# Halves of transposes around a sum, later modulation loads, and index conversions on another engine

**Trace summary.** The page is one execution under the profiler, slowest core; times in us unless marked ns, Lnnn a source line. Parts: engine busy times, 40 slices in busy tenths (PEclk is TensorE's granted clock), DMA queues, the critical chain, the costliest instruction groups (busy, mean ns, idle before and its releaser), DMA issues.

```text
span 1051.8 us, 12874 instructions
## 1 busy us (share of the span) xinstructions
PE 943.4 (90%) x4364; PEld 435.4 (41%) x4364; DVE 602.9 (57%) x1375; ACT 414.1 (39%) x627; POOL 185.0 (18%) x156
## 2 busy tenths in 40 slices
PE   5777569877898979999898899999999999999998
PEld 1233334333343434444444444444444444444443
DVE  5896999975888953335878876322222432222312
ACT  3482857483665633224552532222222421222200
POOL 3130202053565632012211200110000100000000
PEclk8889698998999999999999999999999999999999
DMA  8659356410000031124235214222000112000011
GB/s 272 180 139 309 75 177 202 117 55 26 21 30 20 20 120 61 44 97 121 58 102 160 40 41 160 81 79 82 0 0 1 61 41 100 0 0 0 1 41 41
DMA packets 33738, 83.44 MB, mean 79 GB/s; under 512 B 2848, under 2 KB 2976, under 8 KB 30624
## 3 DMA queue, kind: packets, MB, share of 16 engines
q1 hardware_dynamic: 32544, 74.54, 21.4%
q0 software_dynamic: 1152, 8.39, 4.3%
HBM read 64.04 MB, written 18.87 MB: 79 GB/s over the span
## 4 chain that ended last, share of the span: by engine, by line
PE 65%; DVE 18%; issue 6%; ACT 6%; POOL 2%; DMA 2%; SPq 1%; DVEq 0%; ACTq 0%; POOLq 0%
PE ps L1191 28%; PE ps L1225 22%; PE ps L1158 6%; DVE hid L854 3%; PE ps L1180 3%; DVE R L876 2%; PE ps L1203 2%; PE ps L1146 2%; DVE st L770 1%; DMA xa<-x_dram 1%; DVE hd L885 1%; ACT R L578 1%; ACT h L517 1%; DVE xa L865 1%; POOL work L434 1%
## 5 line engine op out<-in xcount | busy, mean ns | idle before, releaser
L1191 PE MATMUL ps<-h,w_all 128*128 128x512 f16 x1920 | 424.8, 383 | 18.8 <-DVE hd L885 16.3
L1191 PEld LDWEIGHTS ps<-h,w_all 128*128 (+1 forms) x1920 | 188.6, 99 | 252.3 <-issue 19.9
L1225 PE MATMUL ps<-w_all,hid 128*128 128x512 f16 x1056 | 231.1, 381 | 4.7 <-DVE w_all L1075 4.7
L1225 PEld LDWEIGHTS ps<-w_all,hid 128*128 128x128 f16 x1056 | 103.5, 98 | 129.6 <-DVE w_all L1075 5.2
L885 DVE SCALAR_TENSOR_TENSOR hd<-ps,col,sg 128x512 f32<-128x512 f32 x80 | 59.8, 748 | 154.7 <-ACT sg L539 154.7
L539 ACT ACTIVATE sg<-ps,col 128x512 f32<-128x512 f32 x80 | 54.6, 682 | 181.8 <-PE ps L1191 181.2
L910 DVE SCALAR_TENSOR_TENSOR hd<-ps,col,gbB 128x512 f32<-128x512 f32 x32 | 24.0, 751 | 148.4 <-PE ps L1225 148.1
L1180 PE MATMUL ps<-hid,w_all 128*128 128x512 f16 x352 | 90.8, 422 | 12.1 <-DVE hid L854 11.1
L554 ACT ACTIVATE hid<-hd 128x512 f16<-128x512 f32 (+1 forms) x88 | 55.0, 628 | 112.9 <-DVE hd L885 99.6
L1158 PE MATMUL ps<-WQ,work 128*128 128x512 f16 x384 | 89.7, 396 | 7.0 <-POOL work L434 7.0
L434 POOL TENSOR_TENSOR h<-h,h 128x512 f16<-128x512 f32 x32 | 37.4, 1188 | 306.2 <-ACT h L524 306.2
(11 more groups left out here) (115 smaller groups left out, 786.3 us busy)
## 6 DMA issues: line engine op xcount, KB each, us to landing
R<-x_dram SPq DMA_DIRECT2D x16, 1024.0 KB, 6.9
xa<-x_dram SPq DMA_DIRECT2D x14, 1024.0 KB, 6.1
hid<-idx_dram SPq DMA_DIRECT2D x44, 256.0 KB, 5.6
R<-bias_dram POOLq DMA_DIRECT2D x8, 1024.0 KB, 8.3
out_dram<-R SPq DMA_DIRECT2D x32, 256.0 KB, 2.2
x_dram<-R SPq DMA_DIRECT2D x7, 1024.0 KB, 5.1
w_all<-wmod_dram SPq DMA_DIRECT2D x6, 1024.0 KB, 13.2
h<-idx_dram SPq DMA_DIRECT2D x11, 256.0 KB, 2.6
```

Of the source, the lines that this page charges most:

```text
L1191: ins = nc.tensor.matmul(bank(GU[2 * s + t]), W[wp][:, bass.ds(at, P)], h2[hp][:, s, k], start=(k == 0 and i == 0), stop=(k == K - 1 and i ...
L1225: ins = nc.tensor.matmul(bank(QY[par]), hid[hp][:, bass.ds(at, P)], W[wp][:, w_at:w_at + BLK], start=(j == 0 and i == 0), stop=(j == J - 1 ...
```

**Starting point.**

| what | value |
| --- | --- |
| time, median of 3 runs | 1054.35 us (1053.17 to 1059.23) |
| profiled execution's own time, and its span | 1054.04 us, 1051.8 us |
| PE, DVE, ACT, POOL busy | 943.4, 602.9, 414.1, 185.0 us |
| projection (L1158) of blocks 1, 2 and 3 starts at | 81.34, 131.00, 172.41 us |
| first FFN matmul (L1191) starts at | 256.16 us |
| one conversion of an index chunk | 1.14 us on ACT (L561), 2.86 to 3.31 us on POOL (L428) |
| `summed_out` of one chunk on ACT (L569) | 2.40 us |

**Computes.**

```python
mod = (_silu(c) @ wmod).reshape(2, 6, 1, -1)      # sa, ca, ga, sb, cb, gb
ga, gb = sign(ga) * max(|ga|, 0.25), sign(gb) * max(|gb|, 0.25)
h = layernorm(x) * (1 + ca) + sa                  # x is (2, 2048, 512)
q = relu(rope_rotate(h @ W_Q))
a = group_norm(tanh(q + hh_b), gn_weight, gn_bias)         # 32 groups per row
x = x + ga * swapaxes(a, -2, -1).reshape(2, 2048, 512)
h = layernorm(x) * (1 + cb) + sb
g, u = h @ lut[gate_idx].T, h @ lut[up_idx].T     # 1376 outputs; lut has 16 entries
x = x + gb * ((silu(g) * u) @ lut[down_idx].T)
```

**Change tried.** Three things are moved, and none is added or removed. In attention blocks 0 to 2 the sum of chunk w+2 goes between the two halves of the next rows' transposes on PE, and on ACT the conversion of chunk w+5 and the copy-out of chunk w+2 go between the two halves of the affine steps. The three loads of the FFN modulation weights (1 MB each), issued together in block 0, are issued in block 1 (one) and block 2 (two). The conversions of chunks 19, 20 and 21 go from POOL to ACT; 17 and 18 stay on POOL.

```diff
+        POOL_IDX = (AHEAD * NB + 1, AHEAD * NB + 2)
+        def idx_converted(eng, w):
+            if w in POOL_IDX:
+                eng.wait_ge(idx16_late, POOL_IDX.index(w) + 1)
+            else:
+                reach(eng, idx16_ready, w + 1 - (len(POOL_IDX) if w > POOL_IDX[-1] else 0))
...
@@ sync
-                if q == 0:
-                    for s in (SB, CB, GB):
-                        load_mod(s)
+                for s in ((), (SB,), (CB, GB), ())[q]:
+                    load_mod(s)
...
@@ gpsimd
             half_idx(w + 2, 0)
             split_lo(LN_B[0], h2[0][:, 0], h2[1][:, 0])
-            half_idx(w + 3, 1)
-            half_idx(w + 4, 0)
-            split_lo(LN_B[1], h2[0][:, 1], h2[1][:, 1], (0,))
-            half_idx(w + 5, 1)
-            split_lo(LN_B[1], h2[0][:, 1], h2[1][:, 1], (1,))
+            split_lo(LN_B[1], h2[0][:, 1], h2[1][:, 1])
...
@@ scalar, attention block
                 if not last:
-                    affine(q + 1, CA, SA, 0, hq[0], lambda: act.wait_ge(q_ready, A * q + A))
+                    affine(q + 1, CA, SA, 0, hq[0], lambda: act.wait_ge(q_ready, A * q + A), halves=(0,))
                     half_idx(w + 5, 1)
+                    summed_out(w + 2, 0)
+                    affine(q + 1, CA, SA, 0, hq[0], lambda: None, halves=(1,))
...
@@ scalar, after the last attention block
             norm(LN_B[1], xb)
+            half_idx(w + 3, 1)
             summed_out(w, 0)
             affine(LN_B[0], CB, SB, 0, h2[0][:, 0], lambda: None, halves=(1,))
+            half_idx(w + 4, 0)
             summed_out(w + 1, 1)
             affine(LN_B[1], CB, SB, 0, h2[0][:, 1], lambda: None, halves=(0,))
+            half_idx(w + 5, 1)
             summed_out(w + 2, 0)
...
@@ tensor, attention block
                 else:
-                    transpose_x(q + 1, q)
+                    transpose_x(q + 1, q, halves=(0,))
                 sum_chunk(w + 2, 0)
+                if not last:
+                    transpose_x(q + 1, q, halves=(1,))
```

More of the change, by code:

```diff
@@ L228, in build @@
         SELECT_AFTER = [u * 7 // 4 for u in range(NCH - SUMMED)]
-        ACT_IDX = AHEAD * NB + 1
+        POOL_IDX = (AHEAD * NB + 1, AHEAD * NB + 2)
[4 more added lines that the diff above has]
+                reach(eng, idx16_ready, w + 1 - (len(POOL_IDX) if w > POOL_IDX[-1] else 0))
         LN_A = [0, 1, 2, 3, 8, 9, 10, 11]
@@ L255, in load_idx @@
                 if isinstance(w, int) and w < SUMMED:
[L256 to L259, removed]
+                    if w > 1:
+                        idx_converted(sp, w - 2)
                     for d in range(2):
@@ L341, in _ @@
             sp.wait_ge(lo_ready, K * (LN_B[1] + 1))
-            sp.wait_ge(idx16_late, SUMMED - ACT_IDX)
+            sp.wait_ge(idx16_ready, SUMMED - len(POOL_IDX))
             for w in (SUMMED, SUMMED + 1):
@@ L633, in attn_block @@
                     copy_mod(2, (SB, CB, GB))
-                summed_out(w + 2, 0)
+                    summed_out(w + 2, 0)
                 if not last:
@@ L847, in masks_free @@
                 reach(dve, w_sum, w - 1)
[L848 to L851, removed]
+                idx_converted(dve, w)
             def entry_mask(par, v_):
```

**After the run.** The kernel needs nearly the same time, 0.39% less.

The changed kernel takes 1051.54 us (median of 13 runs, 1047.65 to 1054.26); the kernel before took 1055.09 us in the 13 runs beside it (1051.83 to 1059.23). The ratio is 0.9961, 95% interval 0.9945 to 0.9977. That is about 4 us faster, under half a per cent; 1039.5 us was forecast, so most of the gain is missing.

A forecast was written before the change was run, and what follows sets the result against it. Ahead of the first FFN matmul the chain of waits was taken to run mostly through DVE, not PE. Loads -7.5, halves -3 and conversions -4 made about -14.5 us: 1054.35 to about 1040; predicted 1039.5 us, between 1034.5 and 1045.5.

The forecast's parts named there:

- The modulation loads, -7.5 us: Block 1: without 3 MB of loads in front, the next rows arrive in time and DVE's 7.80 us idle goes: -7.5 us.
- The half-sentence that one load in block 1 is too small to delay the next rows: Blocks 1 and 2: one load in block 1 and two in block 2 are small enough not to delay the next rows.
- The halves, -3 us: Attention blocks 0 to 2: a sum fits into PE's 8.26 us gap between transposes; about 1 us a block, -3 us.
- PE isn't the limit: Around the split transposes: DVE waits only 0.51 us before the next masks, so only about 1 us a block was counted.
- The conversions, -4 us: Before the first FFN matmul: conversions on ACT end masks of chunks 19 to 21 some 10 us earlier; 4 us counted.
- the 10 us: Masks of chunks 19 to 21 end some 10 us earlier, with conversions on ACT at 1.14 us each.
- ACT did become the limit: Three conversions (3.4 us) go before ACT's affine steps and copy-outs, the last sums wait; of 10 us, 4 counted.
- The stretch ahead of the first projection, 0 us: From the start to block 0's projection: no difference forecast, 0 us.

**Why the prediction was wrong.**

The main cause of the small gain: splitting the transposes around a sum shortened PE's wait where it did no harm and opened one of 4 us right ahead of the projection, for which the granted clock fell from 1.00 to about 0.5 during its first matmuls. With PE's new wait filled by 16 matmuls whose result nothing reads, and all else as in the change, the kernel ran at 0.9887 of the time before (0.9862 to 0.9912); with the wait as it is, at 0.9961 (0.9945 to 0.9977). With the halves put back together, and the loads and conversions still moved, it ran at 0.9907 (0.9875 to 0.9939).

In the profiled executions the forecast missed by 13.0 us: the span fell by 1.5 us and not by 14.5 us. The halves are the largest part, 5.4 us: -3 us was forecast, and the stretch from the first projection to the first FFN matmul took 2.35 us more with them than without them. The loads and the conversions together gave 7.7 us there instead of 11.5 us, 3.5 us were lost ahead of the first projection, where the change does nothing, and 0.3 us behind the first FFN matmul. The sizes come from one profile of each kernel.

Step by step:

- *The modulation loads, -7.5 us: without them in front, DVE no longer waits for the next rows in block 1.* Right in place, and too large as a whole. DVE's wait of 7.80 us is gone in block 1, and with the loads alone that block fell from 49.62 to 41.37 us. In the whole change it came to 43.29 us, and with PE's wait filled to 42.04 us. The half-sentence that one load in block 1 is too small to delay the next rows failed where it was put to the test: with the loads moved and the halves whole, DVE waited 2.19 to 2.37 us for block 3's rows, and block 2 grew from 41.29 to 43.56 and 44.05 us. In the whole change this wait is absent.
- *The halves, -3 us: a sum goes into PE's wait of 8.26 us between the two pairs of transposes of the next rows.* This is the step that failed, and with the wrong sign: block 0 came out at 44.63 us after 44.79, and block 2 grew from 41.29 to 43.81 us. The step said that the sum fits into PE's idle time and that PE isn't the limit. The sum all but fitted (3.84 us of waiting for masks and 6.17 us of sum, where the wait had been 8.26 us), and PE isn't the limit in that stretch. The step didn't ask where PE would wait instead. The residual on DVE, behind eight masks, sets when the block's last transposes can run, and the projection stands right behind these. PE came to them earlier and idled 3.95 to 4.03 us, where it had idled 0.49 to 1.15 us. The transposes then took 1.97 us instead of 1.31 us and the projection 11.04 to 12.46 us instead of 10.5 us, and DVE waits for the first results of that projection: in block 2 its residual started 41.26 us after the projection, and 39.34 us before the change. With the wait filled, blocks 1 and 2 took 42.04 and 41.28 us: nothing there shows a gain of 1 us a block either. What the halves did spare is the wait for block 3's rows, so that block 2 is 43.81 us with them and 44.05 us without them.
- *The conversions, -4 us: the masks of chunks 19 to 21 end some 10 us earlier, and ACT takes 6 us of that back.* About twice too large, and the 10 us were wrong: chunk 21's masks end 0.9 us earlier, counted from block 3's projection. With the halves put back, the stretch from block 3's projection to the first FFN matmul fell from 83.91 to 81.83 us, 2.1 us less than before; against the kernel with the loads alone moved (85.34 us) it is 3.5 us, but 1.4 us of these are what that kernel's profile had lost here against the kernel before. In the whole change the stretch is 82.56 us, 1.35 us under the kernel before; it opens with a projection of 11.04 us. ACT did become the limit: its first conversion waits 2.44 us for masks and holds back the copy-outs behind it.
- *The stretch ahead of the first projection, 0 us.* In the profiled execution it took 40.03 us, 3.48 us more than before, with the same order of instructions. It took 36.46 to 36.76 us in three of the five profiles and 40.01 to 40.03 us in the other two, one of them the run with the loads alone. So it isn't charged to the change; which of the two lengths the timed runs had can't be seen.

On the clock, the Trainium skill, TensorE: Matmul & The Clock Gate, section "What's actually happening", says that the default state is throttled and that activity releases it. The trace agrees: 0.51 after 4 us of waiting, 1.00 where the same wait was filled with matmuls.

**What to carry to other kernels.**

When work is moved into an idle gap of PE, the gap need not be gone: follow the chain to the next thing that PE waits for, and see what PE runs right after that wait. Here the harm came from the slow start behind the wait and not from its length: filled with work that nothing reads, the wait of 4 us cost nothing that the stages show. A wait of 8.26 us with work behind it that had slack did no such harm in the kernel before: the clock was back at 1.00 when the projection came, which took 10.52 us. Where the new gap can't be closed, a few matmuls on data that is at hand, into a bank that is overwritten next, can keep the granted clock up: here 16 of them in each of three blocks took 4.1 us off the stretch from the first projection to the first FFN matmul.

**What the runs showed that was not expected.**

The two lengths of the stretch ahead of the first projection come, by the traces, from a race of a few tenths of a microsecond between POOL and DVE; no run tested it. In the timelines of the kernel before and of the changed kernel, the second pair of subtractions on POOL stands beside a short DVE operation and then eight masks:

```profile
33.95 2.46 POOL L434 TENSOR_TENSOR work<-h,work 128x512 f16<-128x512 f32 x2 [1.47 <-ACT work L524]
34.13 1.26 DVE L986 TENSOR_SCALAR hd<-hd 32x512 f32<-32x512 f32 x1
36.88 2.75 DVE L854 TENSOR_SCALAR hid<-hid 128x1024 f16<-128x1024 f16 x8
```

```profile
34.21 0.41 DVE L989 TENSOR_SCALAR hd<-hd 32x512 f32<-32x512 f32 x1
34.36 5.52 POOL L439 TENSOR_TENSOR work<-h,work 128x512 f16<-128x512 f32 x2 [1.47 <-ACT work L525]
36.11 2.76 DVE L857 TENSOR_SCALAR hid<-hid 128x1024 f16<-128x1024 f16 x8
```

Where POOL began first (33.95 against 34.13 us), DVE's operation was the one held up, 1.26 us instead of 0.41 us, and POOL was done before the masks. Where DVE began first, POOL's second subtraction (35.61 to 39.89 us) was held up over the whole run of masks, the pair took 5.52 us instead of 2.46 us, and the projection started 3.5 us later. The other three profiles fit: POOL began first in the two with the short stretch, and DVE in the one with the long one. The Trainium skill, SBUF — State Buffer, section "Terms", says of these two engines that they arbitrate for one pair of ports by an exclusive lock and that the loser "fully blocks"; the rows agree with that.
